# Dense-expert stages of a two-block macaron kernel: gate steps moved within a round on VectorE, ScalarE and TensorE

**Profile.** The page is one execution under the profiler, slowest core; times in us unless marked ns, Lnnn a source line. Parts: engine busy times, 40 slices in busy tenths (PEclk is TensorE's granted clock), DMA queues, the critical chain, the costliest instruction groups (busy, mean ns, idle before and its releaser), DMA issues. The chain is left out here.

```text
span 1118.4 us, 17345 instructions
## 1 busy us (share of the span) xinstructions
PE 988.0 (88%) x5240; PEld 603.1 (54%) x5240; DVE 722.3 (65%) x2533; ACT 549.8 (49%) x1066; POOL 380.3 (34%) x452
## 2 busy tenths in 40 slices
PE   6999799979998899999999999947778899995887
PEld 4756566545565466665756665533334456552343
DVE  4598433157885466666598423168887799974876
ACT  6622233326666655547712333236657555544784
POOL 3106778810000223224006788611111256531110
PEclk9999899989999699998999999967889899996999
DMA  9859988854440902004245888756420000000012
GB/s 325 323 178 318 171 222 197 155 165 145 152 149 0 348 19 76 38 38 162 86 160 116 178 208 211 128 185 202 145 75 1 1 0 1 1 0 1 22 54 76
DMA packets 79657, 140.73 MB, mean 126 GB/s; under 512 B 16305, under 2 KB 47393, under 8 KB 77473
## 3 DMA queue, kind: packets, MB, share of 16 engines
q1 hardware_dynamic: 64224, 117.57, 30.7%
q0 software_dynamic: 15360, 22.29, 13.0%
HBM read 82.17 MB, written 58.72 MB: 126 GB/s over the span
## 5 line engine op out<-in xcount | busy, mean ns | idle before, releaser
L737 POOL DMA_INDIRECT ffn_sums<-ffn0a_xT,ffn0a_into x40 | 62.7, 1566 | 17.4 <-issue 9.5
L737 POOL DMA_INDIRECT ffn_sums<-ffn0b_xT,ffn0b_into x40 | 62.6, 1564 | 13.4 <-issue 9.2
L2717 PE MATMUL main_ps_k<-mixing_first_xk,mixing_wk 128*128 128x512 f32 (+1 forms) x96 | 47.0, 613 | 4.2 <-POOL main_opened_mark L1962 4.2
L1768 POOL TENSOR_TENSOR attn_attend_state_m<-attn_attend_state,attn_attend_heads 128x512 f32<-128x512 f32 x15 | 19.1, 1272 | 87.6 <-DVE attn_attend_state L1811 82.1
L2722 PE MATMUL attn_ps_r<-mixing_first_xr,mixing_wr 128*128 128x512 f32 (+1 forms) x96 | 46.3, 606 | 0.0
L1193 DVE TENSOR_TENSOR ffn0a_h<-ffn0a_sg,ffn0a_ps_b 128x160 f32<-128x160 f32 x32 | 10.3, 321 | 54.1 <-ACT ffn0a_sg L1028 54.0
L2291 PE MATMUL main_ps_k<-dense_first_xb,main_w 128*128 128x512 bf16 x128 | 44.6, 435 | 0.5
L1193 DVE TENSOR_TENSOR ffn0b_h<-ffn0b_sg,ffn0b_ps_b 128x160 f32<-128x160 f32 x32 | 10.3, 321 | 53.5 <-ACT ffn0b_sg L1028 53.4
L2732 PE MATMUL attn_ps_y<-mixing_wv,attn_out 128*128 128x256 f32 (+1 forms) x192 | 43.0, 379 | 1.2 <-ACT attn_yn L2674 1.2
L888 PE MATMUL ffn0b_ps_b<-main_x,ffn0b_h 128*32 128x256 f32 (+2 forms) x144 | 43.5, 403 | 0.0
L888 PE MATMUL ffn0a_ps_b<-main_x,ffn0a_h 128*32 128x256 f32 (+2 forms) x144 | 43.5, 403 | 0.0
(11 more groups left out here) (498 smaller groups left out, 2692.4 us busy)
## 6 DMA issues: line engine op xcount, KB each, us to landing
main_spare<-ffn_sums SPq DMA_DIRECT2D x28, 1024.0 KB, 5.4
main_x<-w_experts SPq DMA_DIRECT2D x16, 1536.0 KB, 7.3
ffn_sums<-main_lent SPq DMA_DIRECT2D x36, 512.0 KB, 6.0
ffn_sums<-main_x SPq DMA_DIRECT2D x28, 512.0 KB, 3.7
ffn_rows<-ffn0a_early SPq DMA_DIRECT2D x8, 512.0 KB, 9.4
main_spare<-ffn_sums SPq DMA_DIRECT2D x8, 512.0 KB, 4.5
ffn_rows<-ffn0b_early SPq DMA_DIRECT2D x8, 512.0 KB, 2.9
x_out<-main_x SPq DMA_DIRECT2D x8, 512.0 KB, 2.9
```

The source lines that it names most:

```text
L737: g.indirect_dma_start(out=sums[:, :], out_offset=IndirectOffsetOnAxis(ap=into[:, at, j:j + 1], axis=0), in_=ys[:, n % NY, :], in_offset=N ...
L1768: g.tensor_tensor(state_m[:], state[:], heads[:].unsqueeze(1).to_broadcast([P, 2, D]), ALU.mult).then_inc(s_masked, 1)
L2717: ins = mm(ps_k[0:rows, m % 2], wk[:, k, at:at + rows], xk[:, p, k, :], start=k == 0, stop=k == KD - 1)
```

**Old kernel.**

- median of three runs: 1120.37 us (1120.3 to 1123.81)
- the profiled execution's own time: 1120.31 us
- its span, first to last instruction: 1118.4 us
- ffn1a in it: about 748 to 872 us
- ffn1b in it: about 1018 to 1118 us
- mean granted TensorE clock over the span: 0.936 of full speed

**Task.**

```python
def _L1_ffn_ref(x, router_w, w1, w2, w3):      # 4096 rows in all, D=256, E=8, FF=64, TOPK=2
    expert_scores = x_flat @ router_w.T
    top_scores, selected = jax.lax.top_k(expert_scores, TOPK)
    top_scores = jax.nn.softmax(top_scores, axis=-1)
    x1 = ragged_dot(xb, w1b, gs)               # bfloat16, rows sorted by expert
    x3 = ragged_dot(xb, w3b, gs)
    h = jax.nn.silu(x1) * x3
    routed = ragged_dot(h, w2b, gs)
    # each row's two results, times its two scores, added up
x = x + 0.5 * _L1_ffn_ref(_layernorm(x), ...)  # then x + mixer, then this line again
```

**Change tried.** Three orders are rewritten; no instruction is added or left out.

VectorE (`work` at line 2178): the first two gate steps of block j0 go ahead of the first `prod`; step 2 follows it in part 0, step 3 in part 1, and steps 4, 7, 8, 9 and 10 stand together in part 2, ahead of the part's `h`. Before, they lay in the parts 0, 1, 2 and 3, the last of them behind an `add`.

ScalarE: `gate_t` comes first in a round, the logits of j0 second, and only then silu and b of part 0; before, silu and b were first. The two Tanh come in part 1, ahead of the second half of `act_apply`, and not in part 2.

TensorE: the four transposes of the gates were the first work of a round, for block je. Now they are done for block j0 near the end of the round before, behind `pe_score` and ahead of the last `spread` and of `up(j0, 0)`.

```diff
--- before.py
+++ after.py
@@ -2177,15 +2177,16 @@
 
                 def work(j2, j1, j0, je, jy):
                     for m in range(NM1):
+                        if j0 and m == 0:
+                            gates(j0, 0)
+                            gates(j0, 1)
                         if je:
                             hidden(je, m, 0)
                         if j0:
-                            for n in ((0, 1), (2, 3), (4,), (7, 8, 9))[m]:
+                            for n in ((2,), (3,), (4, 7, 8, 9, 10), ())[m]:
                                 gates(j0, n)
                         if m == 3 and jy:
                             add(jy, 1)
-                        if m == 3 and j0:
-                            gates(j0, 10)
                         if je:
                             hidden(je, m, 1)
                         if m == 1 and jy:
@@ -2228,29 +2229,28 @@
 
                 def work(j2, j1, j0, je, jy):
                     for m in range(NM1):
-                        if je:
-                            keep_ab(je, m)
                         if m == 0:
-                            if j0:
-                                keep_logits(j0)
                             if je:
                                 act.wait_ge(g_turned, je[0] + 1)
                                 after(act, c_made, NM1 * je[0])
                                 s.activation(gate_t[:], ps_g[:, 0:BN], ACT.Copy).then_inc(g_kept, 1)
+                            if j0:
+                                keep_logits(j0)
+                        if je:
+                            keep_ab(je, m)
+                        if m == 1 and j0:
+                            act.wait_ge(diff_made, j0[0] + 1)
+                            after(act, g_step, G_STEPS * (j0[0] - 1) + 8)
+                            s.activation(part[:, 0, :], diff[:], ACT.Tanh, scale=-0.5)
+                            s.activation(part[:, 1, :], diff[:], ACT.Tanh, scale=0.5).then_inc(part_made, 1)
                         if m < 2 and j1:
                             first.act_apply(j1, m)
                         if m == 1 and following and je and not j0:
                             following.act_normed(number(0))
                         if m == 2 and following and je and not j0:
                             following.ln.act(number(0))
-                        if m == 2:
-                            if j0:
-                                act.wait_ge(diff_made, j0[0] + 1)
-                                after(act, g_step, G_STEPS * (j0[0] - 1) + 8)
-                                s.activation(part[:, 0, :], diff[:], ACT.Tanh, scale=-0.5)
-                                s.activation(part[:, 1, :], diff[:], ACT.Tanh, scale=0.5).then_inc(part_made, 1)
-                            if j1:
-                                first.act_turned(j1)
+                        if m == 2 and j1:
+                            first.act_turned(j1)
                     if j1:
                         first.act_turned16(j1)
                         first.act_keep_raw(j1)
@@ -2314,9 +2314,6 @@
                 def work(j2, j1, j0, je, jy):
                     if j0:
                         pe.wait_ge(raw_kept, j0[0] + 1)
-                    if je:
-                        gates(je)
-                    if j0:
                         turn_scores(j0)
                     if je:
                         up(je, 1)
@@ -2338,6 +2335,8 @@
                         down(jy, 1)
                     if j1:
                         first.pe_score(j1)
+                    if j0:
+                        gates(j0)
                     if je:
                         spread(je, 3)
                     if j0:
```

**Estimate beforehand.** ffn1a was taken as bound by VectorE, ffn1b by a ring of waits with no engine full. Terms of -5.4 (ffn1a) and -2.3 (ffn1b) made -7.7 on 1120.3: 1112.6 us, range 1108.0 to 1118.5.

**Outcome.** Faster: a run takes 0.86% less time than it did.

The changed kernel took 1112.4 us (median of 5 runs, 1112.11 to 1115.92) against 1121.46 us for the kernel before (5 runs, 1120.3 to 1123.81): a ratio of 0.9914, 95% interval 0.9888 to 0.9941. Run again later it gave 1111.83 us and 0.9906 (0.9875 to 0.9938). The forecast, 1112.6 us, was right in size and in sign. The experiments show that one of its reasons was not: VectorE's new order alone brings the whole gain, and with the other two parts added the kernel stood 4.5 us higher on the same chip.

The account below looks back on a forecast made before the run.

Parts of the forecast that it names:

- (1): TensorE's gate transposes move to the round's end; VectorE's split is ready there 1.2 us early, ending ffn1b's 1.53 us stall.
- (2): At each round's head ScalarE's silu(0) queues behind the logits: a stalled head gains 0.6 us, an unstalled one loses 0.9.
- the ring: In a full ffn1b round, waits from POOL's shift through ScalarE, TensorE and VectorE back to the shift; 10.0 us in experiments.
- (3): With gate_t off ScalarE's path, silu(1) comes 0.4 us earlier; a full ffn1b round takes 10.2 us against 11.0.
- (4): VectorE's moments come 1.2 us later; POOL's shift ends at T'+1.45, ScalarE wants it at T'+1.47; at worst 5 x 0.3 us.
- The sum for ffn1b: Entry and seven rounds give -3.5 us; one half-clock stretch of 1.2 us stays: -2.3, bounds -4.5 and 0.
- the clock comes back: Rival: without the stalls ffn1b keeps 2.4 GHz, 1.2 us more won, and round 6 of ffn1a too: 1110.2 us; chance 0.15.
- The sum for ffn1a: VectorE's 7.2 us of waits shrink to 1.8, round 6 gives -0.4, round 7 +0.4: -5.4 us, bounds -7 and -2.5.
- they change their name: Rival: in ffn1a VectorE waits for late spread(0) or b(1) instead, losing half of the 5.4 us: 1115.3 us; chance 0.15.
- Round 6: In ffn1a, this round has no combine and returns to TensorE's pace: -0.4 us.
- The clock: Rule that idle gaps between matmul bursts halve TensorE's rate; the trace agreed only in part, so kept as a rival.

Follow-up runs that it names:

- Experiment 3: The kernel before with VectorE's new order alone, TensorE and ScalarE as before: 1107.1 us, ratio 0.9862.
- experiment 4: The kernel before with TensorE's move of the gate transposes alone: 1150.45 us, ratio 1.0236.
- experiment 5: The kernel before with ScalarE's new order alone: 1161.41 us, ratio 1.0321.
- experiment 1: The changed kernel with ScalarE's silu and b of part 0 put ahead of the logits again, gate_t still first: 1109.56 us, ratio 0.988.
- experiment 8: Experiment 3's kernel with the moments of block j2 moved later in ffn1b, behind h(3): 1120.63 us, ratio 0.9982.
- experiment 10: Experiment 3's kernel (VectorE's new order alone) run once more, on the same chip as the changed kernel's rerun: 1107.35 us, ratio 0.9858.
- experiment 11: Experiment 3's kernel with ScalarE applying both halves of the normalisation in part 1, in ffn1b alone: 1108.13 us, ratio 0.9858.
- experiment 6: Experiment 3's kernel with the moments of block j2 moved a part earlier, to part 1, in ffn1b: 1113.47 us, ratio 0.9897.
- experiment 12: Experiment 3's kernel with gate steps 4, 7, 8, 9 and 10 moved to part 3, behind the moments, ffn1b alone: 1112.58 us, ratio 0.9904.

**Why the prediction was right, and where it was not.**

**The total**: 1112.6 forecast, 1112.4 measured; on the profiled execution -7.7 forecast and -5.9 found (1120.31 to 1114.38), which is -7.3 in the two stages and +1.4 in the stages that no edit touches. That the medians agree to 0.2 us is luck: the forecast took its 7.7 us off 1120.3, and the kernel before stood at 1121.46 in the runs with the result, so the gain by the medians is 9.1 us there and 11.6 in the second series.

**(1) The split's slack.** Forecast 1.2 us in hand, found 1.16. `ps_g`'s waits fell from 8.0 to 0.3 us in ffn1b. But the part spoke of the gain as that of TensorE's move, paid for by ScalarE's. This is the step that failed: it asked whether the split would be ready at the new place, and never when it would be needed at the old one. Experiment 3 answers: at the old place it is ready 2.4 us early, there is no stall either, and neither TensorE's move nor ScalarE's new order was needed. By themselves the two cost 27 and 36 us by the ratios (experiments 4 and 5).

**(2) ScalarE's price at the head.** From the transpose of the logits at T = 1046.11: silu(0) at T + 0.49 forecast, 0.48 found; `up` at T + 1.1, found 1.13; spread(0) at T + 2.03, found 2.15. The stop of 0.8 to 0.9 us was 0.85. In a full round it was nearly hidden by the ring (experiment 1); it was paid at the stage's entry, forecast at +0.8 and found at +1.5 and +0.6.

**(3) The round.** 10.2 us forecast (the terms as written add up to 10.26), 10.03 to 10.05 found in rounds 3 to 5. Rounds 2 to 5 together took 40.84 us, forecast 40.8, only because round 2 took 10.73; round 1 took 9.14 (9.8), round 6 9.91 (10.1), round 7 8.66 (8.4). The size was right by luck: the two paths happened to end within 0.1 us, and the forecast walked the one while the other closed the ring.

**(4) The POOL step, "free by a hair".** The shift was to end at T' + 1.45 and did at T' + 1.47; ScalarE wanted it at T' + 1.56. It cost nothing, and that hair is the reason why taking TensorE's stop at the head away did not shorten the round (experiment 1). The prediction treated it as a price that might be paid and not as the next bound.

**The sum for ffn1b** was -2.3: -3.5 with +1.2 for a half-clock stretch that stays. Found -2.9. The stretch did not stay: the rounds from 1037.5 us on have a granted clock of 1.00, so the rounds gave -4.9 us; entry and rest took back 2.0. The rival "the clock comes back" was thus right for ffn1b. For round 6 of ffn1a it was wrong in this profile (12.62 us at 0.75, where the kernel before took 9.88) and half right in the second one (10.68 us).

**The sum for ffn1a** was -5.4, found -4.4, and -9.2 in the second profile of the same kernel. Full rounds of 13.8 to 14.1 were forecast; 13.43 to 13.89 were found, with VectorE at 12.70 to 12.92. VectorE's waits went as forecast (7.2 to 1.7 us), and the rival that they change their name did not come true: 0.9 us for `ps_c` in three waits. Round 6 was forecast at -0.4 and came out +2.7, at half clock, and +0.8 at full: this term was mis-sized, and the clock makes most of its error but not all. The rest goes with TensorE's and ScalarE's moves: in experiment 8, whose ffn1a has VectorE's new order alone, round 6 took 9.73 us at granted clock 1.00, against the 10.68 of the changed kernel, and the stop for silu(0) that it does not have is 0.87 us. So the stop, hidden in the full rounds, seems to be paid here.

**The clock** was the one place where a rule was weighed. The rounds of ffn1b keep 1.00 with a TensorE stop of 0.85 us at each head, and the kernel before had 0.86 after one of about 1.5. In ffn1a the timeline of TensorE in the changed kernel shows which stops mattered, by the duration of the same spread at once behind them:

```profile
775.31 0.58 PE L2300 MATMUL ffn1a_ps_c<-ffn1a_gate_t,main_pick 16*128 16x512 bf16 x1 [2.15 <-DVE ffn1a_h L2167]
...
789.20 0.37 PE L2300 MATMUL ffn1a_ps_c<-ffn1a_gate_t,main_pick 16*128 16x512 bf16 x1 [1.11 <-DVE ffn1a_h L2167]
...
802.63 0.58 PE L2300 MATMUL ffn1a_ps_c<-ffn1a_gate_t,main_pick 16*128 16x512 bf16 x1 [1.95 <-DVE ffn1a_h L2167]
```

Behind the stops of 2.15 and 1.95 us the spread takes 0.58 us, behind that of 1.11 us 0.37, and the rounds that follow stand at 0.77 and 0.98 (windows above). In this profile the longer stops agree with the Trainium skill (TensorE: Matmul & The Clock Gate, "HAM oscillation — how this bites in real kernels"), that gaps between bursts throw the array back to half rate; a stop of 1.11 us did not do it, nor did one of 0.85 us in every full round of ffn1b. Length alone does not decide, however. In the second profile of the same kernel the round from 792.06 us, behind a stop of 1.11 us, had 0.87. In experiment 10 a stop of 1.93 us (785.73 to 787.66 us) left the round behind it at 0.97. In experiment 8 there is one stop of 2.17 to 2.27 us in each of the rounds 2 to 6 of ffn1b, and four of these rounds had 0.87 and one 1.00. And it cost little where VectorE set the pace: the round at 0.77 took 13.9 us and the one at 0.98 took 13.4. In experiment 3 rounds 2 to 5 of ffn1a all had 0.87, and took 13.43 to 13.44 us.

**What to carry to other kernels.**

When a wait is to be removed by moving its producer earlier and its consumer later, work out first what the producer's move does alone; here it did all, and the consumers' moves had, as it seems, a price. Where no engine is full and no wait is long, follow one small wait back through every engine until it meets itself: the ring's length is the round's, and a stop elsewhere is cover, not cost. Then cut the ring where an in-order queue holds unrelated work behind it (experiment 11), not by moving the work on it to where another consumer is near (experiments 6 and 12). What it gave was 0.6 us a round; the total did not show it.

**What the runs showed of the hardware that was not expected.**

The prices of orders on the engines' queues do not add up. TensorE's move costs 27 us on the kernel before and ScalarE's order 36 (ratios 1.0236 and 1.0321), and with VectorE's order under them the two together stand only 4.5 us above VectorE's alone.

Executions of one kernel on one chip spread by 6.4 us (1108.52 to 1114.94) in the second series of the changed kernel, and two of its profiles differ by 4.8 us in ffn1a while each full ffn1b round agrees to 0.02 us. In ffn1a, round 6 alone differs by 1.9 us, with granted clocks of 0.76 and 1.00 between 829 and 843 us:

```profile
829.00:843.00 14.00, 12.07 (x67) 6.26 (x69) 9.96 (x54) 9.99 (x21) 1.10 (x5) 0.76 0.01 2
```

```profile
829.00:843.00 14.00, 10.17 (x71) 5.08 (x71) 11.72 (x58) 10.51 (x23) 1.77 (x7) 1.00 0.00 0
```

The first is the changed kernel's first profile, the second its second one. The same program, with the same order on every engine, drew a half-clock stretch in round 6 in one execution and none in the other, so a term for such a stretch has to be a chance and not a number. The profiles also show how one round passes it on. A round with a long half-clock stretch brings TensorE late to the next first spread, and its stop there is short: after rounds at 0.77 to 0.79 it was 1.11 to 1.17 us; after rounds at 0.97 and 0.98 it was 1.95 to 2.00 us, and the clock fell again. So in the first profile rounds 2 to 6 go 0.77, 0.98, 0.77, 0.98, 0.75, and in the second one round 5 had 0.78 and round 6 had 1.00.
